# A masked graph layer: sign sums one chunk later, totals after the first mask, eight slots in the last group

### Which function is being tuned?

```python
N, F, C = 5000, 128, 16          # A is 0/1 with the diagonal set; y is one-hot
h = jnp.maximum(_layernorm(x, axis=-1), 0.0)
adj = A * (y @ y.T)
row_l1 = jnp.maximum(jnp.sum(jnp.abs(adj), axis=1, keepdims=True), 1e-12)
support = (adj / row_l1) @ h
x = x + 0.9 * support + 0.1 * h0
```

### What does the change do?

The sums of the signs of a chunk are issued on TensorE behind the blocks of the next chunk, and go to a column of one of the three banks that hold the labels, not of the first accumulator bank; they are copied out one chunk into the next group, or at the very end. VectorE takes a group's totals after one mask of the next group and not after two. The ring becomes one flat buffer: five slots of 1,920 columns by two as before, and eight of 1,160 by two in the last group. The chunks whose signs ScalarE checks are another list: before, 3, 7, 11, 15 of the last group; now 5, 9, 13, 17 of the second group and 11, 15 of the last (and the last chunk of every group, both times). `m_rem` has only the remainder's eight rows and is no longer cleared by GpSimd. Two conversions of h on GpSimd come one chunk later.

```diff
@@ -39,11 +39,14 @@
     W1 = F + 1
     W = 2 * F + 1
     LABEL_BANK = 5
-    SIGN_COL = 400
+
+    SIGN_BANK, SIGN_COL = (LABEL_BANK + 2, LABEL_BANK, LABEL_BANK + 1), 500
+
 
 
     CHUNKS = (NB + 1) // 2
-    SLOTS = 5
+    RING = 10 * GW
+    SLOTS = [RING // (2 * w) for w in WIDTH]
     MR = 6
     NEGS = 3
     PART = 10
@@ -51,13 +54,15 @@
 
     H_PARTS = [(0, 4, 0, 0), (4, 10, 0, 4), (10, 20, 1, 0), (20, 30, 0, 0), (30, 40, 1, 0)]
     H_AT = (-1, -1, 2, 5, 9)
-    SPLIT_AT = (-1, -1, 3, 5, 9)
+    SPLIT_AT = (-1, -1, 3, 6, 10)
 
     PIECES = [(0, 6), (6, GROUP[-1])]
     H0_AT = ((0, 15), (0, 18), (1, 3), (1, 6))
     BASE_AT = ((1, 0), (1, 1), (1, 6), (1, 9))
     OUT_AT = 4
     SCALE = 2048.0
+
+    ACT_SIGNS = ((), (5, 9, 13, 17), (11, 15))
     ALPHA, EPS_L1, EPS_LN = 0.1, 1e-12, 1e-5
     YT = P // C
     RK = 500
@@ -68,10 +73,20 @@
         return list(range(2 * c, min(2 * c + 2, NB)))
 
     def sign_on_act(g, c):
-        return c == CHUNKS - 1 or (g == NG - 1 and c % 4 == 3)
+        return c == CHUNKS - 1 or c in ACT_SIGNS[g]
 
     every = [(g, c) for g in range(NG) for c in range(CHUNKS)]
     place = {gc: q for q, gc in enumerate(every)}
+
+    def region(q):
+        g, c = every[q]
+        at = c % SLOTS[g] * 2 * WIDTH[g]
+        return at, at + len(blocks_of(c)) * WIDTH[g]
+
+
+    def held_by(q):
+        at, end = region(q)
+        return max((p for p in range(q) if region(p)[0] < end and at < region(p)[1]), default=None)
 
     def masked_by(q):
         return sum(len(blocks_of(c)) for _, c in every[:q])
...
@@ -240,16 +261,15 @@
 
             for g, c in every:
                 q = place[g, c]
-                slot, bs, w = q % SLOTS, blocks_of(c), WIDTH[g]
-                if q >= SLOTS:
-                    sp.wait_ge(masked, masked_by(q - SLOTS + 1))
-                    sp.wait_ge(checked, checks_by(q - SLOTS + 1))
-                    if signs_by(q - SLOTS + 1):
-                        sp.wait_ge(neg_made, signs_by(q - SLOTS + 1))
+                bs, w, before = blocks_of(c), WIDTH[g], held_by(q)
+                if before is not None:
+                    sp.wait_ge(masked, masked_by(before + 1))
+                    sp.wait_ge(checked, checks_by(before + 1))
+                    if signs_by(before + 1):
+                        sp.wait_ge(neg_made, signs_by(before + 1))
                 j, i = bs[0] * P, FIRST[g] * P
-                sp.dma_start(a_ring[:, slot, 0:len(bs), 0:w],
-                             adj_t[j:j + len(bs) * P, i:i + w].rearrange("(b p) i -> p b i", p=P),
-                             ).then_inc(a_loaded[slot], 16)
+                sp.dma_start(a_of(q), adj_t[j:j + len(bs) * P, i:i + w].rearrange("(b p) i -> p b i", p=P),
+                             ).then_inc(a_loaded[g][c % SLOTS[g]], 16)
                 if (g, c) == (0, 1):
                     for n in range(1, B // PART):
                         load_x(n)
...
@@ -505,18 +521,20 @@
                 for k in range(GROUP[g]):
                     i = (FIRST[g] + k) * P
                     m = min(P, N - i)
-                    nc.tensor.matmul(acc(k, 0, W1)[0:m], m_rem[:, i:i + m], h_sb[:, NB, 0:W1], start=False, stop=False,
+                    nc.tensor.matmul(acc(k, 0, W1)[0:m], m_rem[:, i:i + m], h_sb[0:REM, NB, 0:W1], start=False, stop=False,
                                      skip_group_check=True)
-                    nc.tensor.matmul(acc(k, 0, F)[0:m], m_rem[:, i:i + m], h_sb[:, NB, W1:W], start=False, stop=False,
+                    nc.tensor.matmul(acc(k, 0, F)[0:m], m_rem[:, i:i + m], h_sb[0:REM, NB, W1:W], start=False, stop=False,
                                      skip_group_check=True)
 
             def sum_negatives(g, c):
                 n = signs_by(place[g, c])
+                if (g, c) == (0, 0):
+                    pe.wait_ge(affine_ready, 2)
                 pe.wait_ge(neg_made, n + 1)
                 for s in range(len(blocks_of(c))):
                     for k in range(GROUP[g]):
-                        mm = nc.tensor.matmul(ps[:, 0, SIGN_COL:SIGN_COL + 1], neg[:, n % NEGS, s, k * P:(k + 1) * P],
-                                              h_sb[:, 0, F:W1], start=False, stop=False, skip_group_check=True)
+                        mm = nc.tensor.matmul(ps[:, SIGN_BANK[g], SIGN_COL:SIGN_COL + 1], neg[:, n % NEGS, s, k * P:(k + 1) * P],
+                                              h_sb[:, 0, F:W1], start=(c == s == k == 0), stop=False, skip_group_check=True)
                 mm.then_inc(neg_used, 1)
 
             for g in range(NG):
@@ -528,8 +546,8 @@
                             sum_block(g, b).then_inc(m_used, 1)
                     if c == (17 if g == 0 else 3):
                         sum_remainder(g)
-                    if not sign_on_act(g, c):
-                        sum_negatives(g, c)
+                    if c > 0 and not sign_on_act(g, c - 1):
+                        sum_negatives(g, c - 1)
             sum_last_block()
 
             pe.wait_ge(bad_ready, 1)
...
@@ -655,10 +673,13 @@
                 else:
                     mask_columns(g, b, 0, WIDTH[g])
 
+            def keep_signs(g):
+                dve.wait_ge(neg_used, signs_by((g + 1) * CHUNKS))
+                return nc.vector.tensor_copy(bad[:, SIGN_BAD + g:SIGN_BAD + g + 1],
+                                             ps[:, SIGN_BANK[g], SIGN_COL:SIGN_COL + 1])
+
             def finish_sums(n, first, end):
                 dve.wait_ge(sums_closed, n + 1)
-                if first == 0:
-                    nc.vector.tensor_copy(bad[:, SIGN_BAD + n:SIGN_BAD + n + 1], ps[:, 0, SIGN_COL:SIGN_COL + 1])
                 bank, whole, over = first // PER_BANK, end // PER_BANK, end % PER_BANK
                 totals = ps[:, bank:whole, F:F + (PER_BANK - 1) * W1 + 1:W1]
                 last = nc.vector.tensor_scalar(
@@ -694,18 +715,20 @@
                 dve.wait_ge(label_row_ready, g + 1)
                 for c in range(CHUNKS):
                     q = place[g, c]
-                    dve.wait_ge(a_loaded[q % SLOTS], 16 * (q // SLOTS + 1))
+                    wait_loaded(dve, q)
                     for b in blocks_of(c):
                         mask_block(g, b)
+                        if g > 0 and b == 0:
+                            finish_sums(g - 1, 0, GROUP[g - 1])
+                            scale_rows(g - 1)
                     if (g, c) == (0, 0):
                         for later in range(1, NG):
                             keep_labels(later)
                         find_variance(1)
                     if (g, c) == (0, 1):
                         find_affine(1)
-                    if g > 0 and c == 0:
-                        finish_sums(g - 1, 0, GROUP[g - 1])
-                        scale_rows(g - 1)
+                    if g > 0 and c == 1:
+                        keep_signs(g - 1)
                     if (g, c) == (0, CHUNKS - 4):
                         check_one_hot()
 
@@ -715,6 +738,7 @@
                 finish_sums(NG - 1 + n, first, end)
                 finish_rows(NG - 1, NG - 1 + n, first, end)
 
+            wait_own(keep_signs(NG - 1))
             dve.wait_ge(checked, CHECKS)
             dve.wait_ge(rem_checked, 2)
             wait_own(nc.vector.tensor_scalar(bad_seen[:, :], bad[:, :], 0.0, None, ALU.not_equal))
```

More of the change, by code:

```diff
@@ L96, in sem @@
             return ctx.enter_context(nc.semaphore(name))
-        a_ring = sb("a_ring", [P, SLOTS, 2, GW], F32)
+        a_ring = sb("a_ring", [P, RING], F32)
         m_ring = sb("m_ring", [P, MR, GW], BF16)
@@ L104, in build_masked_adjacency @@
         h_sb = sb("h_sb", [P, B, W], F16)
-        m_rem = sb("m_rem", [P, N], BF16)
+        m_rem = sb("m_rem", [REM, N], BF16)
         rem_adj = sb("rem_adj", [RC, RK], F32)
@@ L136, in build_masked_adjacency, with a_of @@
         ps = ctx.enter_context(nc.psum_tensor("ps", [P, 8, 512], F32))
-        a_u16 = a_ring[:, :, :, :].bitcast(U16)
+        def a_of(q):
+            at, end = region(q)
+            return a_ring[:, at:end].rearrange("p (b i) -> p b i", i=WIDTH[every[q][0]])
         label_row = [ps[:, LABEL_BANK + g, :].bitcast(U8)[:, 0:WIDTH[g]] for g in range(NG)]
@@ L154, in build_masked_adjacency @@
             "p (t i) -> p t i", i=P)
-        g_adj, g_m, g_abs, g_h = (a_ring[:, s, 0, 0:P] for s in range(4))
-        g_rows = a_ring[:, 4, 0, 0:P]
-        g_yi, g_yj = a_ring[0:C, 0, 1, 0:P], a_ring[0:C, 1, 1, 0:P]
+        g_adj, g_m, g_abs, g_h, g_rows = (a_ring[:, s * P:(s + 1) * P] for s in range(5))
+        g_yi, g_yj = (a_ring[0:C, s * P:(s + 1) * P] for s in (5, 6))
         y_loaded = sem("y_loaded")
@@ L165, in build_masked_adjacency @@
         rem_labels_placed, rem_label_placed = sem("rem_labels_placed"), sem("rem_label_placed")
-        a_loaded = [sem(f"a_loaded{s}") for s in range(SLOTS)]
+        a_loaded = [[sem(f"a_loaded{g}_{s}") for s in range(SLOTS[g])] for g in range(NG)]
```

(23 more changed lines are left out.)

### What did one profiled run look like?

The page is one execution under the profiler, slowest core; times in us unless marked ns, Lnnn a source line. Parts: engine busy times, 40 slices in busy tenths (PEclk is TensorE's granted clock), DMA queues, the critical chain, the costliest instruction groups (busy, mean ns, idle before and its releaser), DMA issues.

```text
span 281.4 us, 10230 instructions
## 1 busy us (share of the span) xinstructions
PE 238.4 (85%) x4653; PEld 230.0 (82%) x4653; DVE 253.9 (90%) x244; ACT 218.7 (78%) x211; POOL 211.8 (75%) x104
## 2 busy tenths in 40 slices
PE   0553899978989998869898699999978899999991
PEld 0153899977989998869898688999977899999991
DVE  8999999999897899899876699999699999897985
ACT  2895799999884668789455578777589999897980
POOL 7188797799999865499999999977586398546440
PEclk9959599979999999999999999999999799999996
DMA  7999999999999999999999999999999999999912
GB/s 246 425 393 394 419 421 416 421 418 356 417 415 418 417 421 415 421 417 415 420 419 419 422 414 417 418 419 421 417 404 357 382 397 369 417 418 412 401 41 93
DMA packets 18282, 109.32 MB, mean 389 GB/s; under 512 B 1320, under 2 KB 1400, under 8 KB 18240
## 3 DMA queue, kind: packets, MB, share of 16 engines
q1 hardware_dynamic: 17248, 103.97, 91.3%
q10 hardware_dynamic: 576, 2.62, 2.3%
q0 software_dynamic: 416, 2.09, 1.9%
HBM read 105.93 MB, written 2.62 MB: 386 GB/s over the span
## 4 chain that ended last, share of the span: by engine, by line
DMA 29%; PE 26%; DVE 19%; POOL 12%; issue 8%; ACT 4%; POOLq 0%; DVEq 0%; ACTq 0%; SPq 0%
DMA a_ring<-adj_t 29%; PE ps L484 11%; PE ps L486 11%; DVE m_ring L640 9%; POOL neg L338 9%; PE ps L518 4%; DVE stats L608 3%; ACT h_full L397 3%; DVE class_pos L576 2%; POOL out_sb L346 2%; ACT junk L421 1%; DVE out_sb L685 1%; DVE ps L635 1%; POOL rem_same L324 1%; ACT out_sb L412 1%
## 5 line engine op out<-in xcount | busy, mean ns | idle before, releaser
L640 DVE SCALAR_TENSOR_TENSOR m_ring<-ps,label_col,a_ring 128x1920 bf16<-128x1920 uint8 (+2 forms) x118 | 221.3, 1933 | 21.2 <-DMA a_ring<-adj_t 19.3
L484 PE MATMUL ps<-h_sb,m_ring 128*128 128x129 f16 x1560 | 194.9, 223 | 21.8 <-DVE m_ring L640 10.5
L421 ACT ACTIVATE junk<-a_ring 128x3840 uint8<-128x3840 uint16 (+3 forms) x60 | 174.5, 2915 | 42.1 <-DMA a_ring<-adj_t 42.1
L486 PE MATMUL ps<-h_sb,m_ring 128*128 128x128 f16 x1560 | 194.7, 225 | 0.0
L338 POOL TENSOR_SCALAR neg<-a_ring 128x3840 bf16<-128x3840 f32 (+1 forms) x53 | 160.0, 3031 | 44.6 <-DMA a_ring<-adj_t 44.5
L484 PEld LDWEIGHTS ps<-h_sb,m_ring 128*128 128x128 bf16 x1560 | 155.5, 101 | 25.3 <-DVE m_ring L640 13.3
L486 PEld LDWEIGHTS ps<-h_sb,m_ring 128*128 128x128 bf16 x1560 | 153.9, 99 | 0.6 <-issue 0.6
L518 PE MATMUL ps<-h_sb,neg 128*128 128x1 f16 x1440 | 43.5, 163 | 8.1 <-POOL neg L338 8.1
L518 PEld LDWEIGHTS ps<-h_sb,neg 128*128 128x128 bf16 x1440 | 41.3, 96 | 9.5 <-POOL neg L338 9.5
L397 ACT ACTIVATE h_full<-x_sb,shift,rstd 128x128 f32<-128x128 f32 x40 | 15.8, 480 | 2.1 <-DVE shift L629 2.1
L430 ACT ACTIVATE junk<-a_ring 128x2320 uint8<-128x2320 f32 (+2 forms) x7 | 13.3, 1903 | 0.0
(11 more groups left out here) (70 smaller groups left out, 67.5 us busy)
## 6 DMA issues: line engine op xcount, KB each, us to landing
a_ring<-adj_t SPq DMA_DIRECT2D x38, 1920.0 KB, 18.1
a_ring<-adj_t SPq DMA_DIRECT2D x19, 1160.0 KB, 11.2
x_sb<-x SPq DMA_DIRECT2D x4, 640.0 KB, 15.2
h_full<-h ACTq DMA_DIRECT2D x4, 640.0 KB, 9.5
a_ring<-adj_t SPq DMA_DIRECT2D x2, 960.0 KB, 17.6
result<-out_sb POOLq DMA_DIRECT2D x2, 960.0 KB, 11.5
a_ring<-adj_t SPq DMA_DIRECT2D x1, 580.0 KB, 10.0
result<-out_sb SPq DMA_DIRECT2D x1, 384.0 KB, 2.3
```

The lines of the kernel that those rows point to most:

```text
L421: nc.scalar.activation(junk[k % 2][:, 0:nb * w].rearrange("p (b i) -> p b i", i=w), a_u16[:, q % SLOTS, 0:nb, 0:2 * w:2], ACT.Copy, accum_ ...
L484: nc.tensor.matmul(acc(k, 0, W1), m, h_sb[:, b, 0:W1], start=(b == 0 and k % PER_BANK == 0), stop=False, skip_group_check=True)
L486: mm = nc.tensor.matmul(acc(k, 0, F), m, h_sb[:, b, W1:W], start=False, stop=(b == NB - 1), skip_group_check=True)
L640: nc.vector.scalar_tensor_tensor(m_ring[:, at % MR, i:i + w], label_row[g][:, i:i + w], label_col[:, b:b + 1], a_ring[:, q % SLOTS, b % 2, ...
```

### How long did it take before?

| | us |
|---|---|
| median of 3 runs (lowest, highest) | 282.98 (282.44, 283.06) |
| the profiled execution, its span | 283.17, 281.4 |
| busy in the span: TensorE | 238.4 (85%) |
| VectorE | 253.9 (90%) |
| ScalarE | 218.7 (78%) |
| GpSimd | 211.8 (75%) |
| DMA moved | 109.32 MB, mean 389 GB/s |

### Did it help?

The edit hardly moved the run time (+0.44%).

The changed kernel took 283.83 us (median of 20 runs, 282.71 to 286.14), the kernel before beside it 282.99 us (20 runs, 282.44 to 284.13). The ratio is 1.0044, with a 95% interval of 1.0030 to 1.0058: slower by 0.3 to 0.6%. The direction was the forecast one, the size was not: 0.8 us between the medians and about 1.2 by the ratio, where 3.0 was forecast. The times of the changed kernel also scatter more, over 3.4 us where the kernel before stays within 1.7. The profiled execution of the changed kernel took 284.63 us, 0.8 above its median, that of the kernel before 283.17, 0.2 above: a difference between these two profiles can be larger than the one between the kernels.

The account below looks back on a forecast made before the run. The prediction took loads to bound the first two column groups and TensorE the last. A restart 1.8 us later, 1.0 of sign sums and 0.2 of copy summed to 3.0 us, giving 286.0 us, range 284.0 to 287.6.

Parts of the forecast that it names:

- TensorE alone bounds the last group; the end moves with its restart and its work: Last group: TensorE is the limit, 20.00 us busy of 20.00, so the end moves with its restart and work.
- The restart slips by 1.8 us, for ScalarE's sign pass of chunk 17: Last boundary: the new 3.4 us pass makes ScalarE 2.2 us late, so TensorE restarts 1.8 us later.
- Chunks 3 and 7 bring 1.0 us of sign sums back to TensorE: Last group: two chunks return their sign sums to TensorE, 0.48 us each, together 1.0 us.
- The copy of the sign sums adds 0.2 us ahead of the flag: End of the kernel: the copy, now alone ahead of the flag, adds about 0.2 us.
- No gain from the clock: Last boundary: the granted clock falls to 7 tenths in today's shorter gap, so no gain is expected from it.
- Eight slots feed an engine that isn't waiting for loads: Last group: the ring's eight slots feed TensorE, which was taken not to wait for loads; no gain was counted.

### Why the forecast of a slower kernel was right and its size wrong

In what follows a group is one of the three passes over A, a chunk one of its 20 loads; the restart is TensorE's first matmul of the last group, the landing that of the last full load (chunk 18, of the last group unless said otherwise), and the totals are the first row sums that VectorE takes at the end.

**The main cause.** The new lists of chunks whose signs ScalarE checks made the kernel slower: the changed kernel took 1.0044 times the time of before (1.0030 to 1.0058), and with only the old lists put back into it 0.9999 (0.9986 to 1.0012). Put into the kernel before by themselves, the new lists cost a ratio of 1.0025 (1.0007 to 1.0043). In the profiles they work through TensorE's path in the last group. There they return the sign sums of chunks 3 and 7 to TensorE, about 0.5 us each; with these two alone taken back the stretch from TensorE's restart to the first totals fell from 56.42 to 55.64 us. How the cost divides between the last group's list and chunk 17 of the second group is open: taking back either one gave 1.0007 (0.9987 to 1.0027) and 1.0006 (0.9987 to 1.0025), so each alone seems to take away nearly the whole of it. Near the boundary a late load also falls on another chunk with the new list of the second group than with the old (the last section has it), so the lists may work by the times of the loads too; no run parts the two.

**"TensorE alone bounds the last group; the end moves with its restart and its work."** Half right, and the step that the rest stood on. The end is set by the later of two paths, and before the change they met: TensorE's restart at 218.96 plus 55.5 us, and the landing of the last full chunk at 269.06 plus the two masks, block sums and sign sum that must follow it, 5.4 us, both give 274.5. That both fit is arithmetic, since both stretches are read up to the same totals; that they met is seen in the trace of the kernel before, where TensorE paused 0.12 and 0.17 us for masks at 264.8 and 266.2 and began the last full block at 271.83, 0.06 us after its mask had ended. The 5.4 us came out again (5.42) with the old lists and the sums issued at once, where TensorE's path ended 0.3 us before the load's. Added work counts in full from such a balance, so "slower" was right; work removed counts little. With 19 of 20 parts of the last group's sign sums left out, 7.8 us of TensorE's work, the kernel gained 3.0 us over the changed one, and its first totals came 4.98 us after the landing (6.67 in the changed kernel); part of the gain is a landing 2.2 us earlier, which no run explains in full. The forecast took "20.00 us busy of 20.00" for the sole limit, though VectorE had waited 1.32 us for a load at 257.64 us, which says that no backlog stood between loads and masks. In the changed kernel TensorE's path is the later by 0.9 us (276.1 against 275.2).

**"The restart slips by 1.8 us, for ScalarE's sign pass of chunk 17."** This is the step that failed: the term forecast at 1.8 us measured nothing. The pass took its 3.4 us, but the restart moved by 0.63 in the profile, and 0.68 of movement was already in the landing of chunk 18 of the second group (208.27, then 208.95); counted from that landing the restart took 10.69 us before and 10.64 after. Two things ate the lateness, by the profile. ScalarE began chunk 17 behind a shorter pause of the loads (1.15 us of idle time where it had been 2.69), so chunk 18 waited for it 0.57 us and not 2.2. And the totals, taken 0.65 us earlier after the landing, put VectorE's six scalings (1.64 us) ahead of the mask of block 1; that mask, ready at 220.96, released TensorE's second block at 221.02. A ScalarE on time would only have moved the wait from block 0 to block 1, as it does with the old lists, where block 1 waited 0.70 us. This is one profile, and it leaves unexplained why the kernel with chunk 17 alone off ScalarE's list came out at 1.0006 and not near 1.0044. The 0.68 us of the landing are chance as far as the record goes: 0.63 of them stood already at the first mask of the second group (116.00, then 116.63), which came between 115.65 and 117.22 in the six kernels that run the same program up to there.

**"Chunks 3 and 7 bring 1.0 us of sign sums back to TensorE."** Right: restart to totals grew by 0.90 us.

**"The copy of the sign sums adds 0.2 us ahead of the flag."** Not seen in the end: first totals to the flag took 4.7 us before and 4.8 after, to the end of the span 6.9 and 6.8. So of the forecast 1.8 + 1.0 + 0.2 = 3.0 us the profiles show about 0.0 + 0.9 - 0.1 = 0.8, close to the 0.84 between the medians; the spans of the two profiles differ by 1.4, the rest being the chance of the landing.

**"No gain from the clock."** Right in this pair of profiles: 1.7 us lost behind the restart in both. But it is not fixed: in three of eight profiles, those with the old lists, with the old lists and the sums at once, and with the new lists alone, the granted clock stayed at 1.00 there (with the new lists alone it had fallen once ahead of the boundary). In the slowest run profiled, 286.69 us, it fell twice near the boundary. The granted clock moves between its two levels, 1.2 GHz at 0.50 and 2.4 GHz at 1.00. The falls stood behind waits of TensorE, but the length of the last one does not tell: 1.91 us before and 1.49 in the changed kernel were followed by a fall, 1.68 with the new lists alone was not. With the old lists TensorE's path ended 1.2 us ahead of the load's, so that a fall of 1.7 would cost 0.5, and 12 runs lay within 1.35 us; the changed kernel has no such margin and its runs spread over 3.4 us. That the falls make this scatter is argued. The mean granted clock of its 20 timed runs fits in part: the four slowest (285.68 to 286.14 us) had 0.927 to 0.939, the four of the highest clock (0.964 to 0.978) took 282.71 to 283.79, yet one of 0.930 took 283.27; and the start of the second group varies by 1.6 us as well. The Trainium skill, "TensorE: Matmul & The Clock Gate", section "The HAM clock gate", says that the throttled level is the default and activity releases it, and that how many matmuls run slowly differs from run to run. With one trace for each kernel no run here counts slow matmuls twice; the mean granted clock of one kernel did differ, from 0.927 to 0.978 over the changed kernel's 20 runs.

**"Eight slots feed an engine that isn't waiting for loads."** Wrong in its reason, since the load's path matters. Chunk 18 of the last group landed 60.8 us after that of the second group before (208.27 to 269.06) and 60.4 after. In all profiles with the full work it was 60.8 and 60.9 in the two with five slots and 60.2 to 60.4 in the five with eight. The half microsecond fits the stretch of 212 to 216 us, where the DMA share was 0.92 and 0.88 before and 1.02 after; eight slots were not run by themselves. It was lost again at the end: with sums one chunk later, chunk 17's and 18's both stand between the last full block and the last one (0.98 us together). Undoing that in the last group, with the old lists, cut landing to totals from 5.92 to 5.42 us and gave 0.9985 (0.9975 to 0.9995), the only variant with all the work that beat the kernel before.

### What carries over to other kernels?

Where one engine is busy throughout a stretch and its loads still arrive just in time, price a change against both paths to the end, the engine's restart plus its work and the last landing plus what must follow it; the later one counts, and added work and removed work have different prices. Before a wait is priced by an engine's lateness, look at what the next block waits for: shortening one link of a boundary may put its length before the second block. And work deferred by one step should not pile up behind the last load, where nothing hides it.

### What did the hardware show beside this?

- Clearing a 128 x 5000 tile on GpSimd took 4.33 us in the kernel before, from 1.70 us on, and an operation of VectorE on 128 x 8 elements ran from 1.09 to 6.05, 4.96 us; without the clearing it took 0.76, from 1.10 to 1.86. In both traces it ended within 0.03 us of the last of GpSimd's memory fills, which had followed each other since 0.93 (at 6.03 and at 1.83). The Trainium skill, "SBUF — State Buffer", section "Who interferes with whom", says that GpSimd and VectorE's two-port modes share a pair of ports and that whoever holds it blocks the other for a whole instruction. The two traces agree in the length; they don't show the mode of VectorE's operation, nor why it was held although it had begun 0.6 us ahead of the long fill. The 4.2 us bought 0.86 at the first mask (14.02, then 13.16), since VectorE then waited 3.26 us for x. No run puts the clearing back alone, so what it is worth at the end is not shown.
- Chunks of the second group land 4.66 us apart, but now and then 6.2: chunk 17 before (197.42 to 203.61), chunk 18 after (202.73 to 208.95). In the three profiles with the old list of the second group it was chunk 17 (6.0 to 6.2 us), in the five with a new one chunk 18 (5.7 to 6.2). Where this pause falls decides how late ScalarE enters the boundary. In the last group, too, VectorE waited once for a late load, 1.0 to 1.6 us between 256 and 265 us, in each of the seven profiles with the full work. No run here shows the cause of these pauses.
